# Reordering the prologue of a fused decoder kernel: one projection, one rotation, the first queries and their rows

### What is the reference?

```python
u = x @ B.T                                   # "U"
h[l] = A * h[l-1] + u[l]                      # scan along the sequence: "state"
x = layernorm(x + h @ W.T + b)                # "Y", gives x1
q = rope(x @ Wq.T + bq); k = rope(ctx @ Wk.T + bk); v = ctx @ Wv.T + bv
scores = where(|i - j| <= 50, q @ k.T / 4, -1e9)     # 16 heads of 16 columns
x = layernorm(x + softmax(scores) @ v @ Wo.T + bo)   # "O", gives x2
x = layernorm(x + experts(x))                 # 16 experts, each takes 64 rows of a batch
```

### What was edited?

U of batch 1 moves from slot 5 of step -1 to its slot 0, ahead of the first turn X, and goes into the bank `scoreT[0]`, which no head uses yet; its scan moves to the last slot of step -2 on VectorE. VectorE rotates the first keys at slot 11, between the statistics (slot 9) and the normalising (slot 13) of batch 0, no longer at slot 7, and GpSimd adds the rotated keys after its part of the deviation. For the first queries, the addition and the subtraction for the low part go from GpSimd to VectorE. Of the rows of those queries, for the first half of the heads, one of two sets is issued by ScalarE's queue and the other by SyncE's. The two casts of constants move from step -2 to step -1.

```diff
-        def bank(name):
+        def bank(name, it=None):
+            if it is not None and ahead(it, name):
+                return scoreT[0]
             return work[0 if name in ORDER[0] else 1]
+        def ahead(it, name):
+            return hoisted(it) and name == "U"
         def earlier(it, name):
+            if ahead(it, name):
+                return None, 0
...
+                if it.fixed and it.i - before == -1 and other == "U":
+                    continue
...
+        def first_queries(it, half, which):
+            return hoisted(it) and half == 0 and which == 1
...
-                        for a in range(2):
+                        for a in range(1 if first_queries(it, half, which) else 2):
...
                 if it.fixed and it.i == -2:
                     pool.wait_ge(const_in["rope"], 32)
                     cosine(FIRST_KEYS, 0)
-                    rotate(FIRST_KEYS, 0)
...
                 if there(it, "Q"):
-                    rotate(it, 1)
+                    if not hoisted(it):
+                        rotate(it, 1)
                     if not hoisted(it):
                         lower(it, 0)
-                    lower(it, 1)
+                        lower(it, 1)
...
                 if it.fixed and it.i == -2:
+                    rotate(FIRST_KEYS, 0)
                     lower(FIRST_KEYS, 0)
...
                     heads(it, t)
+                    if t == 0 and hoisted(it):
+                        inputs(it)
...
-                    if t == 5 and there(it, "U"):
-                        first_use(it, "U", "wb")
-                        pe.wait_ge(x_in[it.r % 2], it.pairs(32, 2))
-                        project(it, "U", wb, xT[it.r % 2])
+                    if t == 5 and there(it, "U") and not hoisted(it):
+                        inputs(it)
...
+            def stack_first_queries(it):
+                act.wait_ge(fixed_set, FIXED)
+                for part, landed, copies in ((high[1], high_ready[1], (0, 2)), (low[1], low_ready[1], (1,))):
+                    act.wait_ge(landed, it.lin(1, 2))
+                    for c in copies:
+                        rows = slice(STACK + DH * c, STACK + DH * c + DH)
+                        act.dma_start(q_stack[(it.r + 1) % 2][rows, 0:4, 1].rearrange("d (k f) s -> d k f s", f=KT).bitcast(F32),
+                                      part[64:96].bitcast(F32)).then_inc(stacked[0][1], 16)
...
                         heighten(it, 1)
+                        if hoisted(it):
+                            stack_first_queries(it)
...
+            def turn_first_queries(it):
+                dve.wait_ge(rope_chain, it.lin(2, 4))
+                dve.wait_ge(rot_ready[1], it.lin(1, 2))
+                nc.vector.tensor_tensor(raw[1][:], rope[1][:], rot[1][:], ALU.add).then_inc(turned[1], 1)
+                dve.wait_ge(high_ready[1], it.lin(1, 2))
+                nc.vector.tensor_tensor(low[1][:], raw[1][:], high[1][:].bitcast(F32), ALU.subtract).then_inc(low_ready[1], 1)
...
-                    if it.fixed and it.i == -2 and t == 7:
+                    if it.fixed and it.i == -2 and t == 11:
                         rotated(FIRST_KEYS, 0)
                     if t == 5 and there(it, "Q"):
                         rotated(it, 1)
+                        if hoisted(it):
+                            turn_first_queries(it)
...
+                    if it.fixed and it.i == -2 and t == 15:
+                        scan(FIRST_KEYS)
...
-                    if it.fixed and it.i == -2 and t == 14:
+                    if it.fixed and it.i == -1 and t == 2:
                         for const in ("ident", "band"):
```

More of the change, by code:

```diff
@@ L576, in begin @@
                     pe.wait_ge(freed[other], uses(it, other, before) + FREED_EARLY.get(other, 0))
-                return bank(name)
+                return bank(name, it)
             def heads(it, t):
@@ L664, in keys, with inputs, mixed_inputs @@
                 project(it, "K", wk, cT[(it.r + 1) % 2])
+            def inputs(it):
+                first_use(it, "U", "wb")
+                pe.wait_ge(x_in[it.r % 2], it.pairs(32, 2))
+                project(it, "U", wb, xT[it.r % 2])
+            def mixed_inputs(it):
+                first_use(it, "Y", "ww")
+                pe.wait_ge(freed["U"], uses(it, "U"))
+                project(it, "Y", ww, state, turned_x=True)
             def step(it):
@@ L695, in step @@
                             mm.then_inc(ready["O"], 1)
-                    if t == 5 and there(it, "U"):
-                        first_use(it, "U", "wb")
-                        pe.wait_ge(x_in[it.r % 2], it.pairs(32, 2))
-                        project(it, "U", wb, xT[it.r % 2])
+                    if t == 5 and there(it, "U") and not hoisted(it):
+                        inputs(it)
                     if t == 8 and there(it, "Y"):
-                        first_use(it, "Y", "ww")
-                        pe.wait_ge(freed["U"], uses(it, "U"))
-                        project(it, "Y", ww, state, turned_x=True)
+                        mixed_inputs(it)
                     if t == slot(it)["OX"] and there(it, "OX"):
@@ L952, in statistics @@
                 dve.wait_ge(ready[n], uses(it, n))
-                nc.vector.tensor_tensor(pre[n][:].rearrange("p t d -> p (t d)"), bank(n)[:],
+                nc.vector.tensor_tensor(pre[n][:].rearrange("p t d -> p (t d)"), bank(n, it)[:],
                                         added[:].rearrange("p t d -> p (t d)"), ALU.add).then_inc(freed[n], 1)
@@ L971, in normalise, with scan @@
                 op.then_inc(done, 1)
+            def turn_first_queries(it):
[4 more added lines that the diff above has]
+                nc.vector.tensor_tensor(low[1][:], raw[1][:], high[1][:].bitcast(F32), ALU.subtract).then_inc(low_ready[1], 1)
+            def scan(it):
+                dve.wait_ge(ready["U"], uses(it, "U"))
+                for k in range(KT):
+                    op = nc.vector.tensor_tensor_scan(state[:, k, :], acol[:, k:k + 1].to_broadcast([P, S]),
+                                                      bank("U", it)[:, k * S:(k + 1) * S], 0.0, ALU.mult, ALU.add)
+                op.then_inc(freed["U"], 1)
             def rotated(it, which):
@@ L1009, in step @@
                         statistics(it, "O", x1[(it.r - 2) % 4])
[L1010 to L1016, removed]
+                    if t == 6 and there(it, "U") and not hoisted(it):
+                        scan(it)
+                    if it.fixed and it.i == -2 and t == 15:
+                        scan(FIRST_KEYS)
                     if t == slot(it)["normalise"] and there(it, "O"):
```

### Where does the old version spend its time?

One profiled execution on the slowest core, in us unless ns is written; L12 is line 12 of the kernel. 1 busy time (PEld: TensorE's weight loads), 2 busy tenths in 40 slices (PEclk: granted clock), 3 DMA queues, 4 the chain that ended last, 5 costly groups with the idle time before them and its releaser, 6 DMA issues.

```text
span 1065.3 us, 21270 instructions
## 1 busy us (share of the span) xinstructions
PE 990.0 (93%) x6436; PEld 843.9 (79%) x6436; DVE 728.8 (68%) x2168; ACT 592.2 (56%) x1234; POOL 672.5 (63%) x784
## 2 busy tenths in 40 slices
PE   4699999999999999889999999999999999999990
PEld 3578877778778887658898888888888888888880
DVE  4678888888868998856655686555566656765633
ACT  1155555555565556556656555555565566555642
POOL 5556666666665666456757665766666667676543
PEclk8899999999999999999999999999999999999995
DMA  6343344334433433526666766776676666666736
GB/s 192 85 101 96 102 107 103 102 100 102 103 91 88 105 82 74 194 93 167 193 183 134 172 137 155 149 158 141 157 223 153 152 146 160 139 161 138 187 51 177
DMA packets 114918, 142.56 MB, mean 134 GB/s; under 512 B 15104, under 2 KB 88064, under 8 KB 114688
## 3 DMA queue, kind: packets, MB, share of 16 engines
q1 hardware_dynamic: 86432, 105.56, 34.6%
q0 software_dynamic: 24576, 33.57, 18.2%
q10 hardware_dynamic: 3808, 2.22, 0.7%
HBM read 90.70 MB, written 29.36 MB: 113 GB/s over the span
## 4 chain that ended last, share of the span: by engine, by line
PE 52%; ACT 1%; DMA 1%; issue 1%; POOL 1%; DVE 0%; ACTq 0%; POOLq 0%; SPq 0%
PE attn L1349 16%; PE gate_bank L1349 16%; PE value_bank L1349 16%; PE turn_bank L1359 2%; DMA last<-acc_rows 0%; ACT last L1590 0%; DMA acc_rows<-y,slots_now 0%; PE attn L1432 0%; PE attn L1406 0%; DVE stats L1627 0%; DVE hidden L1620 0%; ACTq L1594 0%; ACT w_hi L1482 0%; POOL rstd L167 0%; ACT y L1509 0%
## 5 line engine op out<-in xcount | busy, mean ns | idle before, releaser
L1294 POOL DMA_INDIRECT acc_rows<-y,slots_now x128 | 205.8, 1608 | 137.2 <-issue 75.6
L787 ACT ACTIVATE probsT<-scoreT 128x356 f32<-128x356 f32 x256 | 117.3, 467 | 133.7 <-PE scoreT L618 107.5
L1620 DVE TENSOR_TENSOR hidden<-gate,value_bank 128x512 f32<-128x512 f32 x128 | 87.9, 686 | 150.5 <-ACT gate L1495 149.2
L945 DVE CUSTOM_DVE_ANT_0 scored<-score,band 128x178 f32<-128x178 f32 x512 | 149.7, 338 | 57.8 <-PE score L589 53.6
L1495 ACT ACTIVATE gate<-gate_bank 128x512 f32<-128x512 f32 x128 | 76.6, 598 | 181.7 <-PE value_bank L1349 172.8
L1349 PE MATMUL attn<-w_hi,h_hi 128*128 128x256 f32 x512 | 146.0, 285 | 0.2
L1349 PE MATMUL attn<-w_lo,h_hi 128*128 128x256 f32 x512 | 143.1, 280 | 0.0
L1349 PE MATMUL attn<-w_hi,h_lo 128*128 128x256 f32 x512 | 143.1, 279 | 0.0
L589 PE MATMUL score<-k_stack,q_stack 96*128 96x178 f32 x512 | 123.3, 324 | 6.0 <-DVE nmax L945 3.1
L589 PEld LDWEIGHTS score<-k_stack,q_stack 96*128 96x128 f32 x512 | 88.0, 192 | 35.9 <-DVE nmax L945 16.6
L618 PE MATMUL scoreT<-q_stack,k_stack 97*128 97x356 f32 x256 | 115.1, 450 | 0.0
(11 more groups left out here) (214 smaller groups left out, 2374.4 us busy)
## 6 DMA issues: line engine op xcount, KB each, us to landing
arena<-in_w SPq DMA_DIRECT2D x96, 512.0 KB
k_stack<-high_k SPq DMA_DIRECT2D x128, 64.0 KB, 2.2
q_stack<-high_q SPq DMA_DIRECT2D x128, 64.0 KB, 2.3
arena<-in_xT SPq DMA_DIRECT2D x16, 256.0 KB, 2.9
arena<-in_x SPq DMA_DIRECT2D x16, 256.0 KB, 3.1
arena<-in_cT SPq DMA_DIRECT2D x16, 256.0 KB, 3.6
k_stack<-low_k SPq DMA_DIRECT2D x64, 64.0 KB, 2.2
q_stack<-low_q SPq DMA_DIRECT2D x64, 64.0 KB, 2.2
```

The lines of the kernel that those rows point to most:

```text
L787: nc.scalar.activation(probsT[g % 2][:, u % HG, :, :].rearrange("p a s -> p (a s)"), scoreT[u % 2][:, 0:2 * SPAN], ACT.Exp, scale=1.0 / DH ...
L945: op = nc.vector.tensor_tensor_reduce(scored[t % 2][:, q, :], score[t % 2][:, q * SPAN:(q + 1) * SPAN], band[:, q, :], -1.0, BIG, ALU.add, ...
L1294: nc.gpsimd.indirect_dma_start(dram["acc"][c], bass.IndirectOffsetOnAxis(ap=now[:, m:m + 1], axis=0), y[m][:], None, compute_op=ALU.add).t ...
L1620: nc.vector.tensor_tensor(hidden[f % 2][:], gate[f % 2][:], value_bank[f % 2][:], ALU.mult).then_inc(hidden_ready, 1)
```

### How fast was the old version?

| What | Value |
|---|---|
| Time, median of 3 (lowest to highest) | 1066.58 us (1066.08 to 1068.34) |
| Profiled execution | 1067.11 us, span 1065.3 us |
| TensorE busy | 990.0 us, 93% |
| VectorE, ScalarE, GpSimd busy | 728.8, 592.2, 672.5 us |
| Chain that ended last, share of TensorE | 52% of the span |
| Addition for the first queries, GpSimd | 1.26 us, from 29.19 |
| First scores of batch 0 begin | 36.84 us |

### What was predicted before the run?

In the prologue a single chain bounds, with TensorE mostly waiting; gains there move everything behind. 2.8 us by Q's end plus 1.5 make 4.3, less slack 3.6, giving 1063.0 us, range 1061.0 to 1065.8.

### Faster or slower?

Change in run time: -0.36%.

The change made the kernel faster, by a little over a third of a per cent. The median is 1064.46 us (1058.15 to 1068.51, 20 runs) against 1067.42 us of the kernel before in runs on the same chips; the ratio is 0.9964, with a 95% interval of 0.9953 to 0.9974, which is 2.8 to 5.0 us; the two medians alone lie 2.96 us apart. Two runs of the kernel before, at 1257.86 and 1418.14 us, were disturbed and are left out of the ratio. The profiled execution took 1064.09 us, with a span of 1062.2 us. Over the whole span nothing stands out: TensorE was busy for 991.0 us and not 990.0, 93% both times. The difference lies in the first 35 us.

A forecast was written before the change was run, and what follows sets the result against it.

The forecast's parts named there:

- The first turn gains only 0.4 us: First turn of x1: U, its input landing at about 16.5, ends at about 20.2, so the turn gains only 0.4 us.
- the earlier statistics would bring the turn a full 1.0 us without U: First turn: with the keys' rotation behind the statistics, it could start at about 19.7 and not at 20.66.
- Q takes 1.97 us and not 3.75, because U leaves TensorE busy ahead of the turn: Q after the first turn: U's some 3.7 us of work brings the clock back, so Q takes 1.97 us, not 3.75.
- 2.8 forecast: Gain by Q's end, from the earlier first turn, the turn about 0.4 us shorter and the faster Q: 2.8 us.
- the clock would be back: At the first turn: U keeps TensorE busy for some 3.7 us right before, so the clock should be up again.
- a fallback of about 2 us: If the clock stays low through Q, about 2 us of gain are left, on the border of no change.
- a late input: Strongest way to slower: slow U pushed past 21 us, ScalarE's issues delaying batch 1's statistics; about 1068 us; slower 0.06.
- From Q's end to the second turn 10.6 us instead of 12.1: U and its scan leave this stretch, VectorE takes on query work: 10.6 us instead of 12.1, 1.5 us less.
- The sum, 4.3 us at the second turn: Gain of 2.8 us by Q's end plus 1.5 us from there to the second turn: 4.3 us.
- The first scores wait for that turn on TensorE, so rows that land earlier gain nothing: Second turn: the queries' rows land earlier through two queues, but the first scores then wait for that turn; no gain counted.
- only a cost on VectorE: Before the second turn: VectorE adds and subtracts for the queries, waiting for ScalarE's copy between, ahead of batch 1's statistics.
- Some of the gain, 0.7 us, reappears as slack: Taken off the 4.3 us sum for slack that reappears, leaving 3.6 us for the whole kernel.

The follow-up runs named there:

- the shorter fill: The kernel before with 14 extra matmuls, on weights alone and read by nobody, ahead of the first turn; 1064.99 us against 1068.58, ratio 0.9968.

### Why was the prediction right, and where it was not?

**The main cause.** U of batch 1, put ahead of the first turn of x1, is the change's whole effect within what the times can tell. With U and its scan moved alone the kernel took 0.9962 of the time before (0.9944 to 0.9980), with the whole change 0.9964 (0.9953 to 0.9974), and with everything but U's move 1.0000 (0.9985 to 1.0016). U acts in two ways: it keeps TensorE busy ahead of the turn, so that the clock is up for the turn and Q, and it leaves the stretch behind Q. The clock by itself is enough for a gain of this size: with U in its old place and 14 matmuls that nobody reads put into the idle time ahead of the turn, the kernel took 0.9968 (0.9951 to 0.9986). In the traces the clock is the greater of the two, 2.27 us against 1.03 from the start of the first turn to the start of the second, where it comes; it came in two of the four traced executions with U ahead.

**The first turn gains only 0.4 us** was right: it started at 20.27 us against 20.66. Earlier statistics (13.90 against 14.98) met a U that waited for its input until 16.94 us and ran at the low clock for 3.50 us. The forecast had 16.5 us and near 3.75. That the earlier statistics would bring the turn a full 1.0 us without U was too much: with everything but U's move the turn stood 6.17 us behind Y's end, and 6.71 in the kernel before, which is 0.54.

**Q takes 1.97 us and not 3.75, because U leaves TensorE busy ahead of the turn** was right for the profiled execution: 1.96 us, the granted clock being 0.50 from 19 to 20 us and 0.99 from 20 to 21. Q ended at 23.60 us against 26.26, 2.7 us sooner, for 2.8 forecast; the forecast's own terms, 0.4 for the earlier turn, 0.4 for the shorter one and 1.78 for Q, make only 2.6. The price of the clock along the path is shown by the matmuls that nobody reads: from the start of the first turn to that of the second it took 15.45 us and not 17.72, both with 14 and with 24 of them.

**That the clock would be back** was expected from the trace of the kernel before, with a fallback of about 2 us named. It was back in two of the four traced executions that had U ahead, one of each kernel, and in the other two this step failed. With U moved alone, and with everything but the keys' order, the profiled executions had Y end later or the input land sooner; U ran at 2.4 GHz in 1.99 and 2.00 us, TensorE idled for 4.16 and 2.73 us before the turn, the clock fell, and Q took 3.75 us. There a fast U went with a slow Q. With U moved alone only the place that U left was then won, 1.03 us from turn to turn (16.69 against 17.72); with everything but the keys' order 2.00 us (15.72), the size of that fallback. The forecast looked for danger in a late input; in these traces it was a late Y or an early input that cost the clock. How often the timed runs had the one or the other is open: they have no trace, and their mean granted clock does not tell (0.974 and 0.980 in the two traces with a slow Q, 0.977 and 0.979 in the two with a fast one). The Trainium skill, "TensorE: Matmul & The Clock Gate", section "What's actually happening", says that the clock's check of TensorE's activity runs on regardless of where a kernel starts, so that one kernel shows different numbers of slow matmuls in different runs. No run here shows it for a single kernel, as each was traced once; in two kernels that both have U ahead, the first turn and Q took 0.60 and 1.96 us and 1.09 and 3.75.

**From Q's end to the second turn 10.6 us instead of 12.1** was right: 34.05 - 23.60 = 10.45 us, and 10.49 in the trace with everything but the keys' order, where Q was slow. So this term does not hang on the clock. The sum, 4.3 us at the second turn, met the measured 4.33 partly by luck: the terms as listed make 4.1, and the largest of them hung on the clock of one execution.

**The first scores wait for that turn on TensorE, so rows that land earlier gain nothing** was wrong. The first scores stand ahead of the turn; they started at 32.41 us, on their rows, and the turn came after them. With the first queries left to GpSimd and one queue, x1 was normalised by 31.62 us, but the scores waited for the rows until 32.94 and the turn followed at 33.44; from turn to turn it took 14.41 us against 13.78. By these two traces this part of the change is worth 0.6 us at most, as the clock was low at those scores, a gain where the forecast had only a cost on VectorE. The six issues took 3.88 us on one queue in the kernel before (31.19 to 35.07) and 2.21 us on two (27.91 to 30.12). The Trainium skill, "DMA: Bandwidth & Descriptors", section "Issuing engines are not separate DMA queues", says that issuing from several engines at once saves only the time that it takes to issue, which is usually small beside the transfer. The traces agree that issue time is saved; here it is 3.88 - 2.21 = 1.67 us, of which at most the 0.6 us reached the second turn.

**Some of the gain, 0.7 us, reappears as slack** was not borne out in kind, and its size cannot be told: the ratio stands for 2.8 to 5.0 us, and the two traces for 3.1. The shift was 4.33 us at the second turn and 4.70 at batch 15; about 1.3 us were lost at the end of the attention block, where the clock fell in that execution (one group of 16 in 1.30 us and not 0.81), and 3.1 us were left at the end of the span. No slack was seen to swallow it in these two traces.

The parts add up in the traces: 2.27 us for the clock, 1.03 for the place that U left and 0.63 for the queries are 3.93 of the 17.72 - 13.78 = 3.94 us from turn to turn. This is a sum of single executions, the 0.63 may hold a little of the clock, and the times cannot tell the two smaller parts.

### What carries over to other kernels?

In a prologue with a single chain, look at what TensorE does in the few microseconds before each matmul of the chain. Here work that filled the idle time was worth more (2.27 us from turn to turn) than work that shortened it (0.54 us at best), and matmuls without a result could do it (1064.99 us against 1068.58). Size them so that they end before the chain arrives: 14 of them, 6.21 us long, brought 0.3%; 24, 10.52 us long, delayed the turn by 3.35 us and brought nothing. A clock read from one trace is one draw; ask what happens when the input lands a microsecond sooner.

### What did the runs show that I had not expected?

- The start of the kernel moves by microseconds between executions: Y of batch 0 ended at 13.95 us in the kernel before, at 12.50 with the queries left as they were, and at 16.41 with the shorter fill. Absolute times of two traces can therefore not be set against each other without a common mark.
- A slow U was the better one for Q: late and at the low clock (3.50 us) it led straight into the turn and a Q of 1.96 us, early and at the full clock (1.99 us) it left 4.16 us idle and a Q of 3.75. For the time of a whole execution that did not decide: one with a Q of 3.75 us took 1062.0 us, the one with 1.96 us 1064.09.
- The low clock can last through a stretch of three projections when waits lie between them: 3.75 us each for Q, U and Y with everything but U's move, where U and Y had taken 1.97 us each in the kernel before.
